# A gated cross-attention and ternary-weight feed-forward block on one core: the kernel planned anew around wide PSUM reads and DMA transposes

**Trace summary.** How to read it: one execution, slowest core, us unless ns; L and a number is a source line. 1 busy time by engine, 2 the same in 40 slices (tenths; PEclk the granted TensorE clock), 3 DMA queues, 4 the chain that set the end, 5 groups by cost and what they waited for, 6 DMA issues and landing times.

```text
span 196.8 us, 3146 instructions
## 1 busy us (share of the span) xinstructions
PE 159.7 (81%) x994; PEld 88.3 (45%) x994; DVE 141.1 (72%) x276; ACT 139.6 (71%) x224; POOL 135.0 (69%) x248
## 2 busy tenths in 40 slices
PE   0170597975999589898998989898999999989773
PEld 0140474743555245454454544444355455444440
DVE  0079565676883946679798998989895665689761
ACT  3019678999799758997897979779785674646620
POOL 2043999999989988879788887879766235246520
PEclk9999999999999969999999999999999999999999
DMA  2499999730000100031403030110101011010121
GB/s 65 149 400 368 387 360 410 261 100 13 0 3 0 53 0 3 0 107 57 145 15 107 2 107 5 53 53 0 57 0 53 11 47 53 0 53 2 67 96 53
DMA packets 10976, 18.29 MB, mean 93 GB/s; under 512 B 1488, under 2 KB 3536, under 8 KB 10960
## 3 DMA queue, kind: packets, MB, share of 16 engines
q1 hardware_dynamic: 10960, 18.09, 26.2%
HBM read 13.90 MB, written 4.19 MB: 92 GB/s over the span
## 4 chain that ended last, share of the span: by engine, by line
POOL 51%; PE 25%; issue 7%; ACT 5%; DVE 5%; DMA 3%; SPq 2%; DVEq 0%; POOLq 0%; ACTq 0%
PE ps L1002 12%; PE ps L1042 9%; POOL raw L360 8%; POOL raw_room L377 7%; POOL xn_ring L345 5%; POOL raw_room L360 4%; POOL xn_ring L351 4%; POOL ln_r L316 4%; POOL rnorm L341 3%; DMA b_col<-in_L_xattn_b_dram 3%; PE ps L1029 2%; POOL h_r L368 2%; POOL ln_nu L319 2%; POOL x_ring L332 2%; POOL ln_ve L315 2%
## 5 line engine op out<-in xcount | busy, mean ns | idle before, releaser
L1002 PE MATMUL ps<-w1T,xqT 128*128 128x512 f16 (+1 forms) x192 | 46.1, 367 | 1.7 <-ACT g_ring L501 0.8
L1002 PE MATMUL ps<-w2T,xqT 128*128 128x512 f16 (+1 forms) x192 | 46.2, 371 | 0.5 <-DVE raw_room L738 0.5
L738 DVE SCALAR_TENSOR_TENSOR raw_room<-ps,deq,g_ring 128x512 f32<-128x512 f32 (+1 forms) x48 | 32.9, 700 | 15.4 <-PE ps L1002 12.2
L1042 PE MATMUL ps<-w3T,raw_room 128*128 128x512 f16 x176 | 40.6, 379 | 2.5 <-ACT raw_room L520 2.3
L501 ACT ACTIVATE g_ring<-ps,deq 128x512 f32<-128x512 f32 (+1 forms) x48 | 31.1, 655 | 10.6 <-PE ps L1002 6.8
L377 POOL TENSOR_SCALAR raw_room<-raw_room,h_scale 128x1408 f32<-128x1408 f32 x15 | 24.7, 1644 | 8.9 <-DVE h_scale L753 8.9
L1002 PEld LDWEIGHTS ps<-w1T,xqT 128*128 128x128 f16 x192 | 18.2, 99 | 19.9 <-ACT g_ring L501 1.6
L510 ACT ACTIVATE junk<-raw_room 128x1408 f16<-128x1408 f32 x16 | 22.0, 1374 | 7.1 <-DVE raw_room L738 7.1
L1002 PEld LDWEIGHTS ps<-w2T,xqT 128*128 128x128 f16 x192 | 18.0, 100 | 19.1 <-DVE raw_room L738 1.8
L520 ACT ACTIVATE raw_room<-ps 128x1024 f16<-128x1024 f16 (+1 forms) x31 | 22.2, 769 | 5.7 <-PE ps L1029 4.8
L745 DVE TENSOR_REDUCE h_max<-raw_room 128x1 f32<-128x1408 f32 x16 | 25.8, 1615 | 0.3
(11 more groups left out here) (80 smaller groups left out, 253.5 us busy)
## 6 DMA issues: line engine op xcount, KB each, us to landing
x_ring<-in_x_dram SPq DMA_DIRECT2D x16, 256.0 KB, 3.1
out_dram<-out_ring SPq DMA_DIRECT2D x16, 256.0 KB, 2.0
raw<-in_L_ffn_w_dram SPq DMA_DIRECT2D x4, 704.0 KB, 10.4
raw_room<-in_L_ffn_w_dram SPq DMA_DIRECT2D x3, 768.0 KB, 9.3
raw<-in_L_ffn_w_dram SPq DMA_DIRECT2D x3, 768.0 KB, 11.8
x_all<-in_ctx_dram SPq DMA_DIRECT2D x4, 256.0 KB, 9.6
raw_room<-in_L_ffn_w_dram SPq DMA_DIRECT2D x1, 512.0 KB, 11.4
raw<-in_L_ffn_w_dram SPq DMA_DIRECT2D x1, 512.0 KB, 11.4
```

What stands on the lines that cost most here:

```text
L738: v.scalar_tensor_tensor(out=h_ring[:, t % 3, lo:hi], in0=ps_up[n % 2][:, 0:hi - lo], scalar=deq[:, t, 1:2], in1=gate[:, t % 4, lo:hi], op ...
L1002: last = m.matmul(bank[n % 2][:, 0:hi - lo], xqT[:, i % XQ, k, :], wT[w][:, k, lo:hi], start=(k == 0), stop=(k == KD - 1))
L1042: last = m.matmul(ps_y[:, :], hqT[:, t % 2, k, :], wT[2][:, k, :], start=(k == 0), stop=(k == KH - 1))
```

**Old kernel.**

| | before |
|---|---|
| median of 3 runs (us) | 197.76 |
| lowest and highest (us) | 197.4 and 199.41 |
| the profiled execution's own time (us) | 198.57 |
| its span (us), granted clock | 196.8, 0.991 |
| PE, DVE, ACT, POOL busy (us) | 159.7, 141.1, 139.6, 135.0 |
| first gate products (us from the start) | between 20 and 40 |

**Computes.**

```python
def _bitlinear(x, w):
    xn = x * rsqrt(mean(x * x, -1) + 1e-6)
    sx = 127.0 / clip(max(abs(xn), -1), 1e-5)
    xq = clip(round(xn * sx), -128, 127) / sx
    sw = 1.0 / clip(mean(abs(w)), 1e-5)
    wq = clip(round(w * sw), -1, 1) / sw
    return einsum('bsd,hd->bsh', xq, wq)

si, sj = ctx @ W[0, :128], ctx @ W[0, 128:]
score = 0.6 * sigmoid(si[:, :, None] + sj[:, None, :] + b) + 0.4 * layernorm(x)
x = x + tanh(g_xattn) * score
y = layernorm(x)
h = silu(_bitlinear(y, w1)) * _bitlinear(y, w2)
out = x + tanh(g_ffn) * _bitlinear(h, w3)
```

**Change tried.** The kernel is rewritten with the same tiles and the same products.

- x1 is made without its mean (the mean is known from the statistics of x and a sum that the tanh accumulates), so that the normalising pass over x1 on GpSimd falls away; the mean comes back as a bias when the output is evicted.
- Gate, up and last product keep 3, 3 and 2 of the 8 banks. One instruction of 1,408 columns evicts a gate or an up product; each has one buffer.
- From the fifth tile on x is turned by a DMA transpose; h is for all tiles but the last, and w3 as well. All of them are issued from the one queue that also carries the loads and the stores.
- The rounding moves into conversions to f16 small numbers and clipping; VectorE converts nine of the groups of w1 and w2, evicts four of their turns and clips w3.
- Scores of ctx are products on GpSimd and sums on VectorE, in place of matmuls.
- The output is evicted by ScalarE and x1 is added on VectorE, for all but two tiles.
- Small per-row factors are computed for pairs of tiles, and the orders of all engines and loads are new: w1 comes before the x tiles, and last products are put back behind the gate and up products.

```diff
+    UNITS = [(0, 1), (1, 2), (2, 4), (4, 6), (6, 8), (8, 10), (10, 12), (12, 14), (14, 16)]
...
+    CONV_DVE = [[0, 1, 2, 3, 4, 5], [0, 2, 4], []]
+    CONV_POOL = [[], [1, 3, 5], [0, 1, 2, 3]]
+    OUT_DVE = [[2, 4], [2, 4]]
+    OUT_ACT = [[0, 1, 3, 5], [0, 1, 3, 5]]
...
+            def turn_w3(r):
+                sp.wait_ge(w3_clip, r + 1)
+                sp.dma_start_transpose(w3T[:, r, :, :], w3q[:, r, :]).then_inc(w3_in[r], 16)
+
+            def turn_x(i):
+                sp.wait_ge(xq_done, i + 1)
+                if i >= XT:
+                    sp.wait_ge(up_ps, i - XT + 1)
+                sp.dma_start_transpose(xqT[:, i % XT, :, :], xq[:, i % XQ, :]).then_inc(xT_in[i % XQ], 16)
+
+            def turn_h(t):
+                sp.wait_ge(hq_done, t + 1)
...
+                sp.dma_start_transpose(hqT[:, t % HT, :, :], hq[:, t % HQ, :]).then_inc(hT_in[t % HQ], 16)
...
+            def silu(t):
+                act.wait_ge(deq_gate, UNIT[t] + 1)
+                if t >= GATES:
+                    act.wait_ge(h_done, t - GATES + 1)
+                act.wait_ge(gate_ps, t + 1)
+                s.activation(gate[:, t % GATES, :], ps_gate[:, 0:H], ACT.Silu,
+                             scale=deq[:, 0, t:t + 1]).then_inc(silu_done, 1)
...
-            def hidden(t, c):
...
-                v.scalar_tensor_tensor(out=h_ring[:, t % 3, lo:hi], in0=ps_up[n % 2][:, 0:hi - lo],
-                                       scalar=deq[:, t, 1:2], in1=gate[:, t % 4, lo:hi], op0=ALU.mult,
-                                       op1=ALU.mult).then_inc(h_done, 1)
...
+            def hidden(t):
...
+                v.scalar_tensor_tensor(out=hid[:, t % HS, :], in0=ps_up[:, 0:H], scalar=deq[:, 1, t:t + 1],
+                                       in1=gate[:, t % GATES, :], op0=ALU.mult, op1=ALU.mult).then_inc(h_done, 1)
...
+            def add_x(t):
+                dve.wait_ge(y_out, t + 1)
+                o = out_ring[:, t % OUTS, :]
+                v.tensor_tensor(o, o, c_all[:, t, :], ALU.add).then_inc(out_done, 1)
...
+            def gate_product(t):
+                if t >= 1:
+                    pe.wait_ge(silu_done, t)
+                product(t, 0, ps_gate, gate_ps)
+
+            def up_product(t):
                 if t == 0:
-                    w_left(2, NG - 1)
+                    w_left(1, NG - 1)
+                else:
+                    pe.wait_ge(h_done, t)
+                product(t, 1, ps_up, up_ps)
...
+            turn_last()
             last_product(14)
             last_product(15)
```

More of the change, by code:

```diff
@@ L63, in flamingo_gated_ffn, with count @@
            w3.rearrange("(t p) h -> p t h", p=P)]
-    W_ROWS = [KH, KH, KD]
+    UNITS = [(0, 1), (1, 2), (2, 4), (4, 6), (6, 8), (8, 10), (10, 12), (12, 14), (14, 16)]
+    UNIT = [u for u, (lo, hi) in enumerate(UNITS) for _ in range(lo, hi)]
+    BY_PE = 4
+    XQ = 4
+    XT = 8
+    GATES = 4
+    HS = 4
+    HQ = 3
+    HT = 4
+    OUTS = 3
+    BY_DVE = T - 2
     PIECES = [[(0, 3), (3, 6), (6, 9), (9, 11)], [(0, 3), (3, 6), (6, 9), (9, 11)],
               [(0, 1), (1, 2), (2, 3), (3, 4)]]
-    NP = 4
+    ABS_ACT = [[(0, 0, 3), (2, 6, 9), (3, 10, 11)], [(0, 0, 3), (1, 3, 6), (2, 6, 9), (3, 9, 11)], [(0, 0, 1), (1, 1, 2), (2, 2, 3), (3, 3, 4)]]
+    ABS_DVE = [[(1, 3, 6), (3, 9, 10)], [], []]
+    NABS = 8
     GROUPS = [(j, min(j + 2, KH)) for j in range(0, KH, 2)]
     NG = len(GROUPS)
[L72 to L86, removed]
+    CONV_DVE = [[0, 1, 2, 3, 4, 5], [0, 2, 4], []]
+    CONV_POOL = [[], [1, 3, 5], [0, 1, 2, 3]]
+    OUT_DVE = [[2, 4], [2, 4]]
+    OUT_ACT = [[0, 1, 3, 5], [0, 1, 3, 5]]
+    def count(lists, w, last):
+        return sum(len(lists[i]) for i in range(w)) + len([g for g in lists[w] if g <= last])
     es = ExitStack()
@@ L216, in flamingo_gated_ffn @@
         xT_sb = sem("xT_sb")
-        deq_done = sem("deq_done")
+        xT_in = [sem(f"xT_in{i}") for i in range(XQ)]
+        x1_done = sem("x1_done")
+        deq_gate = sem("deq_gate")
+        deq_up = sem("deq_up")
         gate_ps = sem("gate_ps")
@@ new lines, in turn_h, with store @@
+            def turn_h(t):
+                sp.wait_ge(hq_done, t + 1)
+                if t == 0:
+                    for r in range(KD):
+                        sp.wait_ge(w3_in[r], 16)
+                if t >= HT:
+                    sp.wait_ge(y_ps, t - HT + 1)
+                sp.dma_start_transpose(hqT[:, t % HT, :, :], hq[:, t % HQ, :]).then_inc(hT_in[t % HQ], 16)
+            def store(t):
+                sp.wait_ge(out_done, t + 1)
+                sp.dma_start(out_t[t], out_ring[:, t % OUTS, :]).then_inc(out_st[t % OUTS], 16)
@@ L277, in _ @@
+            load_x(8)
             load_x(5)
+            load_w(2, 1)
             load_ctx(3)
-            load_w(2)
-            load_x(6)
+            load_w(2, 3)
             load_x(7)
[L282 to L289, removed]
+            load_x(9)
@@ new lines, in _ @@
+            turn_w3(0)
+            turn_w3(1)
+            turn_w3(2)
+            turn_w3(3)
+            turn_h(0)
+            turn_h(1)
+            turn_x(4)
+            load_x(10)
+            turn_x(5)
+            load_x(12)
+            load_x(11)
+            load_x(14)
+            turn_h(2)
+            load_x(15)
+            load_x(13)
+            turn_x(6)
+            turn_h(3)
+            turn_x(7)
+            turn_h(4)
+            turn_x(8)
+            turn_x(9)
+            store(0)
@@ new lines, in _ @@
+            turn_x(10)
+            turn_x(11)
+            turn_h(5)
+            store(1)
+            store(2)
+            turn_x(12)
+            store(3)
+            turn_h(6)
+            store(4)
+            turn_x(13)
+            store(5)
+            turn_h(7)
+            turn_h(8)
+            turn_h(9)
+            store(6)
+            turn_x(14)
+            store(7)
+            turn_x(15)
+            store(8)
+            turn_h(10)
+            turn_h(11)
+            turn_h(12)
@@ L291, in _ @@
+            store(9)
+            turn_h(13)
+            store(10)
+            turn_h(14)
+            store(11)
+            store(12)
+            store(13)
+            store(14)
+            store(15)
+            for s in range(OUTS):
+                sp.wait_ge(out_st[s], 16 * len(range(s, T, OUTS)))
         @block.gpsimd
@@ new lines, in _ @@
+            mulj(1)
+            slopes_x(2)
+            conv_w(1, 1)
+            affine_x(1)
+            conv_w(1, 3)
+            slopes_x(3)
+            conv_w(1, 5)
+            affine_x(2)
+            affine_x(3)
+            muli(1)
+            mulj(2)
+            rnorm_x(1)
+            conv_w(2, 0)
+            rnorm_x(2)
+            quant_x(1)
+            conv_w(2, 1)
+            quant_x(2)
+            quant_x(3)
+            conv_w(2, 2)
+            floor_h(0)
+            conv_w(2, 3)
@@ L409, in _ @@
[L409 to L432 removed]
+            quant_h(1)
@@ new lines, in _ @@
+            dequant_h(0)
+            slopes_x(5)
+            muli(2)
+            rnorm_x(3)
+            affine_x(6)
+            affine_x(7)
+            quant_x(4)
+            muli(3)
+            floor_h(2)
+            quant_x(5)
+            quant_h(2)
+            dequant_h(1)
+            floor_h(3)
+            rnorm_x(4)
+            affine_x(8)
+            affine_x(9)
+            slopes_x(6)
+            quant_x(6)
+            quant_x(7)
+            quant_h(3)
+            rnorm_x(5)
@@ new lines, in _ @@
+            slopes_x(7)
+            floor_h(4)
+            dequant_h(2)
+            dequant_h(3)
+            quant_h(4)
+            dequant_h(4)
+            affine_x(10)
+            floor_h(5)
+            affine_x(11)
+            quant_x(8)
+            affine_x(12)
+            quant_x(9)
+            affine_x(13)
+            floor_h(6)
+            rnorm_x(6)
+            rnorm_x(7)
+            quant_x(10)
+            quant_x(11)
+            floor_h(7)
+            quant_h(5)
+            dequant_h(5)
@@ new lines, in _ @@
+            floor_h(8)
+            floor_h(9)
+            slopes_x(8)
+            quant_x(12)
+            quant_x(13)
+            quant_h(6)
+            dequant_h(6)
+            affine_x(14)
+            quant_h(7)
+            dequant_h(7)
+            affine_x(15)
+            quant_h(8)
+            dequant_h(8)
+            quant_h(9)
+            dequant_h(9)
+            rnorm_x(8)
+            floor_h(10)
+            quant_x(14)
+            add_mean(14)
+            quant_x(15)
@@ L434, in _ @@
+            add_mean(15)
+            floor_h(11)
+            quant_h(10)
+            dequant_h(10)
+            quant_h(11)
+            dequant_h(11)
+            floor_h(12)
+            floor_h(13)
+            quant_h(12)
+            dequant_h(12)
+            quant_h(13)
+            dequant_h(13)
+            floor_h(14)
+            quant_h(14)
+            dequant_h(14)
+            floor_h(15)
+            dequant_h(15)
```

(311 more changed lines are left out.)

1126 lines of the change are left out of this document (452 added, 674 removed).

**Forecast.** The prediction took TensorE and VectorE to bound the kernel together. Products starting at about 30 us, 133 us for 16 tiles, about 9 us for the end and 3 us of waits gave 175 us, range 163 to 194 us.

**Effect.** Run time went down by 10.6%.

The changed kernel takes 177.44 us (177.09 to 177.91, four runs) beside 198.41 us for the kernel before (197.4 to 199.41, four runs); the ratio is 0.8945 with a 95% interval of 0.8886 to 0.9004, a gain of 21.0 us.

The account below looks back on a forecast made before the run.

Parts of the forecast that it names:

- the first step: Steady part before the change: TensorE and VectorE bound together, busy 18.85 and 18.77 of 20 us; ScalarE and GpSimd have slack.
- The change takes most from TensorE: TensorE: 12.5 us of turns of h go to DMA transposes; three products stay, 132.9 us or 8.3 us per tile.
- VectorE stays near the bound at about 150 us: VectorE: wide evictions save about 5 us, conversions, score sums and x1 additions offset this; 8 to 8.5 us per tile.
- Products start at 30 us and then go at 8.3 us per tile, with 3 us of waits: Products on TensorE: start after w1 is loaded and converted, 133 us for 16 tiles, waits for single gate and up buffers.
- The last max, scale, turn, product and store add 9 us: End of the kernel: the last tile's remaining operations add about 9 us after the 16 tiles of products.
- The other side: DMA queue: 30 transposes at over 5.5 us each make 165 us, ending at about 200 us; chance of slower 0.13.

**Why the prediction was right in its number, and where its steps failed.**

The prediction was 175 us with a range of 163 to 194 us, and the time is 177.44 us. The direction and size were right, but the first step named the wrong limit, and in the sum the products took 7.2 us longer than forecast while the start and the end took 6.9 us less. That these cancelled was luck.

The main cause of the gain: the kernel before was held by several engines at nearly the same pace, GpSimd first, and the change took work from TensorE, GpSimd and ScalarE at once (22.9, 14.1 and 35.0 us of busy time). Put back into the changed kernel as work that nothing reads, the 11 turns of h for each tile on TensorE cost 6.9 us, one pass over x1 on GpSimd 7.0 us, and a pass on ScalarE in place of the evictions of the turned h 3.5 us. Gate and up evictions in three pieces cost 2.5 us. All four together cost 15.8 of the 21.0 us (193.28 against 177.44 us). From the other side, with 9 of the 11 turned blocks and about 2 us per tile on GpSimd left out, the kernel before saved 10.1 us. Work that nothing reads puts an engine's time back but not the waits of others for its results, so these are prices and not an exact division of the gain. The other 5 us lie in what was not put back: the orders of engines and loads, the scores without matmuls, the turns of x and w3, and those waits. Which of these was not tried.

1. *TensorE and VectorE bound the kernel, GpSimd has slack.* This step failed. It took the slack from GpSimd's busy time in one stretch, 120 to 140 us (16.53 of 20 us). From 40 to 80 us GpSimd was busy 36.8 of 40 us, and in the middle the chain of waits shows GpSimd's instructions one behind the other, 8.77 us per tile. With 9 of 11 blocks of the turn of h left out, the kernel before saved only 2.0 us; with about 2 us per tile left out on GpSimd it saved 7.4 us. Most of that lay before the first of the last products, which started 6.9 us earlier; in the middle the pace improved only to 8.62 us per tile, with TensorE busy 38.3 and VectorE 37.9 of the 40 us from 100 to 140 us. So the two that the step named stand close behind GpSimd.

2. *The change takes most from TensorE.* Right for the work (159.7 to 136.8 us busy), and right for the changed kernel from 111.8 us on, where the chain that ended last is TensorE alone and each turn put back cost its full 0.61 us. Wrong as the whole account of the gain: with one GpSimd pass put back, and nothing on TensorE, TensorE's busy time from 100 to 120 us fell from 18.24 to 15.80 us.

3. *VectorE stays near the bound at about 150 us.* It measured 143.3 us. Wide evictions saved 32.9 - 26.9 = 6.0 us where 5 were estimated; the addition of x1 cost 686 ns, not the 1016 ns of an instruction that also sums. The step holds, with a total that was 7 us too high: VectorE is busy 38.2 of the 40 us from 40 to 80 us, and the chain that ended last runs through it from 44 to 63 us and then mostly through GpSimd up to 106 us.

4. *Products start at 30 us and then go at 8.3 us per tile, with 3 us of waits.* The start was right (28.7 us). The pace was mis-sized in both directions: the 8.3 us are busy times of the kernel before, where the products come in pieces between other work, while 12 matmuls without a gap take 2.38 us and the three products 7.13 us. The first 23 of 48 products took 83 us (28.7 to 111.8 us), 10.8 us for three, with the chain in VectorE and GpSimd; the other 25 took 60 us, 7.2 us for three. Together they took 143.2 us where 136 us were forecast.

5. *The last max, scale, turn, product and store add 9 us.* Behind the last product only 3.4 us remained (171.95 to 175.3 us). TensorE worked without a gap on four older last products from 157.08 to 166.58 us, and the last max and scale ran beside them. With the start 1.3 us early, the products 7.2 us longer and the end 5.6 us shorter, the sum came out at the span of 175.3 us.

6. *The other side: transposes that hold the one queue.* It needed over 5.5 us of the queue for each, and it did not come. The profile after gives the median from issue to landing:

```profile
hqT<-hq SPq DMA_TRANSPOSE x15, 3.7
xqT<-xq SPq DMA_TRANSPOSE x12, 2.6
w3T<-hqT SPq DMA_TRANSPOSE x4, 3.6
```

One behind the other they would make 101 us of the 175.3 us, and they also overlapped: two turns of h were issued at 132.19 and 133.99 us. TensorE waited 0.4 us for a turned h and 2.7 us for a turned x. The Trainium skill, "VectorE: DVE Perf Modes", section "The three transpose paths", gives a 128x128 block 390 ns on TensorE and 1309 ns by DMA. The Trainium skill, "VectorE: DVE Perf Modes", section "Rules for kernel authors", advises TensorE where PSUM will do as the destination. The trace agrees on the order, with 0.61 us for 11 blocks on TensorE, their evictions not counted, and 3.7 us by DMA. Two runs speak against the advice here: beside the DMA transposes, the same turns on TensorE cost 6.9 us, and a pass on ScalarE about as long as their evictions 3.5 us, while the DMA engines had room (a share of 0.33 to 0.66 from 80 to 160 us). A changed kernel that turns h on TensorE in place of the DMA transposes was not tried.

**What to carry to other kernels.**

Look for the pace-setter in the chain of waits over several tiles, and read busy shares stage by stage: an engine that is busy 83% can be the pace when its small dependent instructions follow each other without a break. Where engines stand within a few per cent of each other, relieving one pays little (2.0 us here for 7.5 us of work), and a change pays when it takes work from several of them. To price a removed piece, put it back as work that nothing reads; that gives the price of its engine's time, without the waits for its result.

**What the runs showed of the hardware that was not expected.**

A DMA transpose of 128x1408 f16 (360 KB) landed 3.7 us after its issue and one of 128x512 (131 KB) after 2.6 us; from these two it is 97 and 50 GB/s, and, as an estimate from the difference, 208 GB/s beyond a fixed part of about 2 us. The Trainium skill, "Advanced Engine Details and Errata", section "X-Bar Transpose (TRN2)", expects 350 to 400 GB/s for a core; single transposes here stayed far below that, and no run here shows many at once.

GpSimd's power of one column took 0.55 to 0.57 us in the median of its three uses in the kernel before, not far from a whole rounding pass of 512 columns (0.69 us); three of them per tile stood in its chain. In the changed kernel a power for a pair of tiles took 0.70 to 0.72 us.

TensorE's granted clock fell after the start of the changed kernel. Gate and up products of after in three stretches (length, PE, PEld, granted clock, DMA share, GB/s):

```profile
28.00:33.00 5.00, 4.15 (x12) 1.48 (x12) 1.00 1.06 390
40.00:50.00 10.00, 5.32 (x15) 1.89 (x16) 0.66 0.01 1
50.00:60.00 10.00, 8.34 (x41) 3.60 (x40) 1.00 0.54 104
```

1.00 is 2.4 GHz, and 0.66 a mixture of that and 1.2 GHz; TensorE had been busy 5.2 and 6.2 us of the two 10 us before it fell, and 5.8 us of the 10 us before it was back at 1.00. A matmul took 5.32 / 15 = 0.35 us at 0.66 and 0.20 us in the stretch behind it. The clock is not all of it: the first gate product, from 28.7 us on, also took 4.15 / 12 = 0.35 us a matmul in a stretch at 1.00. Why is open.
